# The order of work in a first attention: copies, norms, stores, half loads, and three blocks of the next stage

**Profile.** How to read it: one execution, slowest core, us unless ns; L and a number is a source line. 1 busy time by engine, 2 the same in 40 slices (tenths; PEclk the granted TensorE clock), 3 DMA queues, 4 the chain that set the end, 5 groups by cost and what they waited for, 6 DMA issues and landing times.

```text
span 1670.2 us, 27336 instructions; the slowest of 8 cores (1656.2 to 1670.2 us)
## 1 busy us (share of the span) xinstructions
PE 1500.4 (90%) x8850; PEld 756.3 (45%) x8904; DVE 1142.0 (68%) x2081; ACT 962.1 (58%) x1331; POOL 271.9 (16%) x311
## 2 busy tenths in 40 slices
PE   2687888756899999999998999999799999999999
PEld 1333444322344444444446666666534444444444
DVE  3555668867677777777755666665677777777774
ACT  4786987667555555555545455444346464646453
POOL 1011111101112222222201111111211212121210
PEclk9888998878899999999999999999999999999999
DMA  9988868545335555555255555564533434343423
GB/s 170 247 291 255 279 190 227 177 164 196 82 83 126 101 126 101 127 101 120 39 129 130 118 136 130 123 136 109 172 89 69 103 69 102 72 99 74 98 40 100
DMA packets 282650, 221.35 MB, mean 133 GB/s; under 512 B 240512, under 2 KB 240912, under 8 KB 280464
## 3 DMA queue, kind: packets, MB, share of 16 engines
q1 hardware_dynamic: 270288, 190.78, 43.8%
q0 software_dynamic: 12224, 28.84, 8.6%
HBM read 147.22 MB, written 31.46 MB: 107 GB/s over the span
## 4 chain that ended last, share of the span: by engine, by line
PE 70%; DVE 8%; ACT 8%; DMA 7%; issue 6%; SPq 1%; DVEq 0%; POOL 0%; ACTq 0%; POOLq 0%
PE pb L792 24%; PE pb L813 17%; PE pb L866 6%; PE pbf L813 5%; PE pb L672 3%; PE pb L728 2%; PE pbf L906 2%; PE pb L906 2%; PE pb L890 2%; DMA xt<-x 2%; DMA r_hbm<-xt 1%; DMA w<-w_t 1%; PE pbf L922 1%; PE pb L922 1%; ACT kfT L1237 1%
## 5 line engine op out<-in xcount | busy, mean ns | idle before, releaser
L792 PE MATMUL pb<-w,xqT 128*128 128x512 fp8e4 x2048 | 451.7, 381 | 8.7 <-DVE hbuf L1583 6.7
L813 PE MATMUL pb<-w,hqT 128*128 128x512 fp8e4 x1504 | 405.4, 379 | 0.0
L792 PEld LDWEIGHTS pb<-w,xqT 128*128 128x128 bf16 x2048 | 199.5, 98 | 258.1 <-issue 25.5
L1182 ACT ACTIVATE hbuf<-hbuf 128x1024 f32<-128x1024 f32 x128 | 135.2, 1056 | 293.4 <-DVE hbuf L1583 289.5
L813 PEld LDWEIGHTS pb<-w,hqT 128*128 128x128 bf16 x1504 | 147.1, 98 | 177.5
L813 PE MATMUL pbf<-w,hqT 128*128 128x512 fp8e4 x480 | 181.9, 379 | 0.0
L1176 ACT ACTIVATE hq<-hq,cst 128x1024 bf16<-128x1024 f16 x128 | 136.6, 1137 | 64.2 <-DVE hq L1616 64.2
L1187 ACT ACTIVATE sqjunk<-hbuf 128x1024 fp8e4<-128x1024 f32 x128 | 135.3, 1057 | 12.3 <-ACT hbuf L1182 0.7
L1583 DVE SCALAR_TENSOR_TENSOR hbuf<-pb,fx,b1r 128x512 f32<-128x512 f32 x128 | 94.2, 748 | 57.2 <-PE pb L792 54.1
L1583 DVE SCALAR_TENSOR_TENSOR hbuf<-pb,warena 128x512 f32<-128x512 f32 x128 | 94.0, 748 | 51.8 <-PE pb L792 48.3
L866 PE MATMUL pb<-xnT,warena 128*128 128x256 bf16 x1024 | 118.0, 275 | 2.8 <-DVE am L1687 2.8
(11 more groups left out here) (251 smaller groups left out, 2274.4 us busy)
## 6 DMA issues: line engine op xcount, KB each, us to landing
w<-w_t SPq DMA_DIRECT2D x32, 1024.0 KB, 10.5
xt<-r_hbm SPq DMA_DIRECT2D x52, 512.0 KB, 4.5
w<-w_t SPq DMA_DIRECT2D x35, 512.0 KB, 6.9
r_hbm<-xt SPq DMA_DIRECT2D x24, 512.0 KB, 3.0
stage<-w_t SPq DMA_DIRECT2D x23, 512.0 KB, 6.1
y<-xt SPq DMA_DIRECT2D x15, 512.0 KB, 3.2
r_hbm<-xt POOLq DMA_DIRECT2D x8, 512.0 KB, 9.6
xt<-x POOLq DMA_DIRECT2D x8, 512.0 KB, 9.2
```

What stands on the lines that cost most here:

```text
L792: m = e.matmul(pb[cb % 4][:], xqT[n % 2][:, 128 * ic:128 * ic + 128], W8[:, 4096 * cb + 512 * ic:4096 * cb + 512 * ic + 512], start=(ic == ...
L813: m = e.matmul(m2_bank(n, oh), hqT[:, 128 * hc:128 * hc + 128], W8[:, o:o + 512], start=(hc == 0), stop=(hc == 31))
L1182: e.activation(hj, hj, Act.Gelu).then_inc(S["a_gl"], 1)
```

**Timings so far.**

| what | value |
|---|---|
| time, median of 3 | 1670.01 us (1667.65 to 1670.76) |
| profiled execution | 1671.29 us, span of its slowest core 1670.2 us |
| spans of the 8 cores | 1656.2 to 1670.2 us |
| TensorE matmuls busy | 1500.4 us (90%) |
| VectorE busy | 1142.0 us (68%) |
| ScalarE busy | 962.1 us (58%) |
| GpSimd busy | 271.9 us (16%) |
| chain that ended last | PE 70%, DVE 8%, ACT 8%, DMA 7%, issue 6% |

**Computes.**

```
x = x + attn_a(layernorm(x))     # time mixing with a decaying state
x = x + ffn(layernorm(x))        # two linear layers, weights ternary
x = x + attn_b(layernorm(x))     # linear attention with features
x = x + ffn(layernorm(x))        # the same feed-forward weights

attn_a(x):
  x_prev = x shifted by one position
  k = (x * mix_k + x_prev * (1 - mix_k)) @ Wk.T        # v and r alike
  state: num = sa + exp(u + k) * v;  den = sb + max(sum(exp(u + k)), 1e-6)
         sa = ew * sa + exp(k) * v;  sb = ew * sb + sum(exp(k))      # 16 heads
  out = (sigmoid(r) * num / den) @ Wo.T

ffn(x): h = gelu(bitlinear(x, w1)); return bitlinear(h, w2)
bitlinear(x, w): rmsnorm(x), 8 bit rounding by row, w -> {-1, 0, 1} by mean(|w|)
```

**Patch.**

- The half tiles use their slots in another order. The first three go into the stage buffer, and are loaded as soon as the constants held there have been used; the next six wait for the single whole tile that lay in their slot, where the first of all waited for all 32.
- The exponentials of the second decay matrix (`em`) come after the second pair of norms. From the second turn on, the norm of the odd tile is put off into the next turn on VectorE, ScalarE and GpSimd; the even one stays.
- Stores and loads of tiles have their own places in GpSimd's list, some ahead of `guard`.
- On TensorE the transposes of the next two tiles come after `output(2 * gg - 1)`.
- On VectorE `weighted`, `ternary`, `difference`, `residual`, `mix`, `quotient` and `gate` change places; on ScalarE `tanh_r(gg, 2)` and `(gg, 3)` follow `quant(gg, 5)`.
- The first feed-forward tile is normed, quantised and turned earlier in the last turn, and three of its eight hidden blocks run ahead of `g_transposes(15)` and `output(15)`.

The diff, cut (slot names and HALF_LATE, which follow from the new order of slots, are left out):

```diff
     def half_slot(i):
-        k = (8, 9, 10, 11, 12, 13, -1, -2, -3)[i % 9] if i < 27 else HALF_LATE[i - 27]
+        k = (-1, -2, -3, 8, 9, 10, 12, 11, 13)[i % 9] if i < 27 else HALF_LATE[i - 27]
...
     def load_half(e, i):
         if i == 0:
-            e.wait_ge(S["a_wq"], 32)
+            e.wait_ge(S["v_cst"], 4)
+        if 3 <= i < 9:
+            e.wait_ge(S["a_wq"], (26, 26, 27, 28, 31, 32)[i - 3])
...
     def attn_a_dma(e):
-        e.dma_start(out=xs(0), in_=xv_[:, 0, :]).then_inc(S["d_x0"], 16)
+        for t in (0, 1):
+            e.dma_start(out=xs(t), in_=xv_[:, t, :]).then_inc(S["d_x%d" % t], 16)
...
-        e.dma_start(out=xs(1), in_=xv_[:, 1, :]).then_inc(S["d_x1"], 16)
...
             if gg == 8:
-                x_turn(e, 0)
...
+            if gg == 7:
+                x_turn(e, 0)
...
GpSimd, attn_a_gpsimd:
         for gg in range(8):
+            if gg == 1:
+                a_root(e, 5)
+                store(0)
+            if 1 < gg < 6:
+                load(2 * gg + 4)
             guard(2 * gg)
+            if 1 < gg < 7:
+                a_root(e, 2 * gg + 3)
             guard(2 * gg + 1)
+            if 0 < gg < 7:
+                store(2 * gg - 1)
             if gg == 1:
-                exchange(0)
-            if gg:
-                exchange(2 * gg - 1)
+                load(6)
+            if 0 < gg < 6:
+                load(2 * gg + 5)
             if gg < 6:
                 a_root(e, 2 * gg + 4)
-                a_root(e, 2 * gg + 5)
-            if gg:
-                exchange(2 * gg)
+            if gg == 7:
+                x_roots(e, 0, 0)
+            if 0 < gg < 6:
+                store(2 * gg)
...
TensorE, attn_a_tensor:
             if gg:
                 g_transposes(2 * gg - 1)
-            if gg < 7:
-                x_transposes(2 * gg + 2)
-                x_transposes(2 * gg + 3)
+            else:
+                x_transposes(2)
+                x_transposes(3)
...
                 output(2 * gg - 1)
                 if gg in (3, 4):
                     wsum(gg - 3)
+                if gg < 7:
+                    x_transposes(2 * gg + 2)
+                    x_transposes(2 * gg + 3)
                 e.wait_ge(S["v_mr"], gg + 1)
...
+        for u in a_order[-5:]:
+            a_evacuated(e, *u)
+        for cb in range(3):
+            hidden_block(e, 0, cb)
         g_transposes(15)
         output(15)
...
ScalarE, attn_a_scalar:
-        for h in range(16):
-            e.activation(em[:, 128 * h:128 * h + 128], lags[:, 128:256], Act.Exp, scale=nlam[:, h:h + 1])
...
         for gg in range(8):
-            if gg < 7:
-                norm(2 * gg + 2)
-                norm(2 * gg + 3)
+            if gg == 0:
+                norm(2)
+                norm(3)
             for j in range(4):
                 exp_k(gg, j)
             if gg == 0:
+                for h in range(16):
+                    e.activation(em[:, 128 * h:128 * h + 128], lags[:, 128:256], Act.Exp, scale=nlam[:, h:h + 1])
...
                 product(0, 2, "a_pr", "p_r")
+            if 0 < gg < 7:
+                norm(2 * gg + 2)
             quant(gg, 0)
+            if 0 < gg < 7:
+                norm(2 * gg + 3)
...
+            if gg == 7:
+                x_quant(e, 0)
+                x_whole(e, 0)
+            quant(gg, 5)
             tanh_r(gg, 2)
             tanh_r(gg, 3)
-            quant(gg, 5)
             g_evac(2 * gg)
...
VectorE, attn_a_vector:
         for gg in range(8):
+            if gg == 1:
+                residual(0)
             if gg:
                 quotient(gg - 1, 1)
                 gate(gg - 1, 1)
-            if gg == 1:
-                residual(0)
...
+            if gg == 1:
+                norm(5)
+            elif 0 < gg < 7:
+                norm(2 * gg + 3)
             key_sums(gg, 0)
...
-            ternary(gg, 0)
             weighted(gg, 0)
             weighted(gg, 1)
+            ternary(gg, 0)
...
             key_sums(gg, 1)
+            if gg:
+                residual(2 * gg - 1)
+            ternary(gg, 1)
             if gg < 7:
                 difference(gg + 1)
-            ternary(gg, 1)
-            if gg:
-                residual(2 * gg - 1)
...
+            quotient(gg, 0)
+            gate(gg, 0)
...
             if gg < 7:
                 mix(gg + 1, g["xk"], "a_pk", "v_mk")
...
-            quotient(gg, 0)
-            gate(gg, 0)
...
             if gg < 6:
                 norm(2 * gg + 4)
-                norm(2 * gg + 5)
```

More of the change, by code:

```diff
@@ L106 @@
          ("fx", [128, 96], F32), ("sqjunk", [128, C], FP8)]
-HALF_LATE = (8, 9, 10, 11, 12, 13, -1, -2, -3, 10, 11, 12, 13, -1, -2, -3, 12, 13, 14, 15, -1, -2, -3, 13, 14, 15, -1,
-             16, 17, -2, 18, 19, -3, -1, -2, 16, 17)
+HALF_LATE = (-1, -2, -3, 8, 9, 10, 11, 12, 13, -1, -2, -3, 10, 11, 12, 13, -1, -2, -3, 12, 13, 14, 15, -1, -2, -3, 14,
+             15, -1, 16, 17, 18, 19, -2, -3, -1, 16)
 NDH = ((0, 6), (6, 11), (11, 16))
@@ L259, in half_slot @@
     def half_slot(i):
-        k = (8, 9, 10, 11, 12, 13, -1, -2, -3)[i % 9] if i < 27 else HALF_LATE[i - 27]
-        return ("d_su%d" % (-1 - k) if k < 0 else "d_sw%d" % (k - 16) if k > 15 else "d_st%d" % (k - 8)), k
+        k = (-1, -2, -3, 8, 9, 10, 12, 11, 13)[i % 9] if i < 27 else HALF_LATE[i - 27]
+        return ("d_su%d" % (-1 - k) if k < 0 else "d_sw%d" % (k - 16) if k > 15 else "d_st%d" % (4, 7, 5, 2, 6, 3, 0, 1)[k - 8]), k
     def half_buf(i):
@@ L548, in store, with load @@
             e.dma_start(out=r1v[:, t, :], in_=xa(t)).then_inc(S["d_r%d" % (t % 6)], 16)
[L550 to L556, removed]
+        def load(t):
+            k = t % 6
+            e.wait_ge(S["d_r%d" % k], 16 * (t // 6))
+            e.dma_start(out=xa(t), in_=xv_[:, t, :]).then_inc(S["d_y%d" % k], 16)
         def guard(n):
@@ L588, in attn_a_gpsimd @@
                                 op=Alu.mult).then_inc(S["g_sb"], 1)
-        x_roots(e, 0, 0)
     def attn_b_gpsimd(e):
@@ L831, in ffn_tensor @@
                 e.wait_ge(S["d_xt"], 16 * n + 16)
-                for cb in range(2 if n == 16 else 0, 8):
+                for cb in range({0: 3, 16: 2}.get(n, 0), 8):
                     hidden_block(e, n, cb)
@@ L1118, in attn_a_scalar @@
         e.activation(g["pw"][:], past, Act.Exp, scale=hs[:, 3:4]).then_inc(S["a_dec"], 1)
-        for h in range(16):
-            e.activation(em[:, 128 * h:128 * h + 128], lags[:, 128:256], Act.Exp, scale=nlam[:, h:h + 1])
-        for ci in range(2):
-            e.activation(g["left"][:, 16 * ci:16 * ci + 16], nlam, Act.Exp, scale=left[:, ci:ci + 1])
-        e.activation(hs[:, 4:5], hs[:, 3:4], Act.Exp, scale=256.0).then_inc(S["a_dec"], 1)
         for gg in range(8):
-            if gg < 7:
-                norm(2 * gg + 2)
-                norm(2 * gg + 3)
+            if gg == 0:
+                norm(2)
+                norm(3)
             for j in range(4):
@@ L1130, in attn_a_scalar @@
             if gg == 0:
+                for h in range(16):
+                    e.activation(em[:, 128 * h:128 * h + 128], lags[:, 128:256], Act.Exp, scale=nlam[:, h:h + 1])
+                for ci in range(2):
+                    e.activation(g["left"][:, 16 * ci:16 * ci + 16], nlam, Act.Exp, scale=left[:, ci:ci + 1])
+                e.activation(hs[:, 4:5], hs[:, 3:4], Act.Exp, scale=256.0).then_inc(S["a_dec"], 1)
                 product(0, 2, "a_pr", "p_r")
+            if 0 < gg < 7:
+                norm(2 * gg + 2)
             quant(gg, 0)
+            if 0 < gg < 7:
+                norm(2 * gg + 3)
             if gg < 7:
@@ L1152, in attn_a_scalar @@
             quant(gg, 6)
-            if gg == 7:
-                x_quant(e, 0)
-                x_whole(e, 0)
             quant(gg, 7)
@@ L1308, in ternary @@
                     e.wait_ge(S[half_slot(i)[0]], half_count(i))
+                    if half_done(i)[1] == 1:
+                        e.wait_ge(S["a_wq"], 32)
                     if half_done(i)[1] > 1:
@@ L1464, in attn_a_vector @@
                 g_evac(2 * gg - 1)
-            ternary(gg, 0)
+            if gg == 1:
+                norm_shift(5)
+            elif 0 < gg < 7:
+                norm_shift(2 * gg + 3)
             weighted(gg, 0)
             weighted(gg, 1)
+            ternary(gg, 0)
             if gg in (3, 4):
@@ L1478, in attn_a_vector @@
             ternary(gg, 2)
+            if gg == 0:
+                weighted(0, 2)
+                weighted(0, 3)
             if gg == 7:
@@ L1482, in attn_a_vector @@
                 x_stats(e, 0, step, after)
+                x_center(e, 0, step, after)
+            quotient(gg, 0)
+            gate(gg, 0)
+            if gg == 7:
+                x_scale(e, 0, step, after)
             if gg < 7:
                 mix(gg + 1, g["xk"], "a_pk", "v_mk")
+            if gg:
+                weighted(gg, 2)
+                weighted(gg, 3)
             ternary(gg, 3)
-            quotient(gg, 0)
```

(18 more changed lines are left out.)

**Predicted.** TensorE is over 95% busy from about 420 us, so only the first attention's waits could shrink. Gains of 12, 4, 4, 8 and 4 us sum to 32, taken as 30: 1640 us expected, 1616 to 1666.

**Outcome.** New time over old: 1.0103, so slower.

The changed kernel takes 1688.35 us (median of 4 runs) against 1668.83 us (median of 4 runs of the kernel before beside it). The ratio is 1.0103, with a 95% interval of 1.0089 to 1.0117: slower by some 17 us. (Ratios here are over undisturbed runs; one run of the changed kernel, at 1741.63 us, had a die at a lower granted clock.) The profiled execution took 1683.4 us, the span of its slowest core is 1682.4 us, and the cores lie between 1671.7 and 1682.4 us.

A forecast was written before the change was run, and what follows sets the result against it.

The forecast's parts named there:

- fewer waits for the gate's copy: First attention: nine half loads issued earlier remove perhaps a third of the copy waits, 12 us, and 4 us of the gate's.
- The second pair of norms ahead of the mask exponentials: Start of first attention: mask exponentials moved behind the second norms give back about 4 of 6.0 us of TensorE's wait.
- Earlier stores and loads with the odd norm put off: First attention: early store and load, odd norm put off to the next turn, take about 8 us of residual waits.
- Three blocks ahead of the last output: Wait before the last turn: three blocks of eight matmuls, 9.1 us of work, fill it; about half won, 4 us.
- The way to the other side: Transposes behind the odd output lose 2 us in each of six turns, early loads compete: 1682 us; slower, chance 0.10.

**Why the prediction was wrong.**

The prediction was 1640 us (1616 to 1666), faster by 30 us; the kernel took 1688.35 us, 1.0103 times as long as before.

**The main cause** is one new wait in the last turn of the first attention (a turn is timed here from one of ScalarE's copies of the gate out of PSUM to the next; the output projection reads that copy). A half tile of weights that ScalarE needs (half 55) was given the slot of a half tile that VectorE reads (half 50), and on VectorE 8.1 us of other work (391.8 to 399.9 us) were put ahead of that reading. The load went out at 402.23 us, and ScalarE, which runs its list in order, stood for 10.97 us; behind it the gate's copy came at 420.69 us, TensorE waited 22.5 us for it, and the last turn took 59.7 us in place of 44.2 (medians of the cores). With seven slot numbers changed so that half 55 no longer follows half 50, the kernel took 1.0021 of the time before, in place of 1.0103. With the slots left and VectorE's reading of half 50 put ahead of the new work, the wait fell to 0.7 us on one core (8.4 us there in the changed kernel) and the time to 1.0055 (1.0029 to 1.0082). Single cores say the same: those with a mean granted clock of 0.955 or more took 1677.9 us in the changed kernel (median), 1661.7 in the kernel before, 1668.2 with the other slots and 1668.8 with VectorE's step moved, so this wait is 9 to 10 of some 16 us.

**The rest of the last turn.** On the slowest cores of the two profiles it grew by 17.2 us (43.61 to 60.86). ScalarE's waits for half tiles and for VectorE, from 375 us to the gate's copy, grew from 8.0 us (5.4 and 2.6) to 22.3 us (8.7, 11.0 and 2.6). The two quantising steps of the first feed-forward tile, which now stand ahead of the gate's copy, are 2.4 us (412.77 to 415.14). That makes 16.7 of 17.2 us. The 8.7 us are a wait for VectorE that the change brought (half 49 behind half 46); it stays with the other slots, at 7.5 us. No run took it away.

**The step that failed: fewer waits for the gate's copy.** The prediction took nine half loads that go out earlier, and counted 12 us less of waiting for the copy and 4 us less for the gate. The first half tile's load does go out at 195.9 us in place of 220.0, and in turns 5 and 6 ScalarE's waits for half tiles fell from 19.6 to 7.8 us (sums of the medians over the cores). But the turns did not get shorter by it (46.8 and 54.0 us, before 45.7 and 53.9): ScalarE waited there 5.4 us for the late transposes and 1.8 us for VectorE instead. And the order of the slots is one chain to the end, and its tail was not followed: in the last turn the waits for half tiles rose from 8.1 to 18.5 us. TensorE's waits for the gate's copy went from 40.2 us (36.3 and 3.9, in two kinds of bank) to 79.1 us (71.2 and 7.9). The direct waits for the gate did go.

**The second pair of norms ahead of the mask exponentials, 4 us.** Nothing of this came, and hardly any could. ScalarE's second norms, on the slowest core of the kernel before and then of the changed one:

```profile
47.97 2.37 ACT L1066 ACTIVATE axln<-xt,ax 128x1024 bf16<-128x1024 f32 x2 [0.80 <-DVE ax L1339]
...
43.08 2.37 ACT L1082 ACTIVATE axln<-xt,ax 128x1024 bf16<-128x1024 f32 x2 [9.13 <-DVE ax L1361]
```

Already in the kernel before ScalarE was done with the exponentials 0.80 us ahead of these norms (0.76 to 0.80 us on all cores) and waited for VectorE. In the changed kernel the exponentials went out of the way (they start after the norms, 47.3 us), and the norms still waited for VectorE. Its second tile came by a load of x of 24.79 us, which is on the chain, and its work on the first decay matrix (37.23 to 42.86 us) stands ahead of its last step for these norms. The wait of TensorE for them rose from 6.0 to 9.2 us. The first pair did start earlier, since its second tile is loaded ahead of the small constants (first transposes at 16.1 in place of 24.0 us), which the prediction had not counted. But the first output then stood 2.4 to 6.4 us for its weights, and started no earlier than before (76.5 to 79.4 us, before 76.9 to 79.0): the weights' load, which went out 12.4 us earlier and landed no earlier, sets the end of this part, and not the norms.

**Earlier stores and loads with the odd norm put off, 8 us.** Turn 2, where the kernel before waited for a store of 14.76 us and a load of 9.97 us, went from 52.1 to 45.9 us, and the chain of the changed kernel from 100 to 170 us holds no transfer of a tile: 6.2 us won. But putting off the odd norm has a price that the sum left out. In turns 3 and 4 it costs 5.4 and 3.5 us, since the norms come later and the transposes with them, and ScalarE's copy of x slips 5.6 us behind. With the norms and transposes put back from the fourth turn of the list on, turns 3 and 4 fell to 41.9 and 43.9 us, and the kernel to 1.0052.

**Three blocks ahead of the last output, 4 us.** This term held. With the blocks put back the kernel took 1.0117 (1.0098 to 1.0135) in place of 1.0103 (1.0089 to 1.0117), so they are not the cause of the loss. These times of the slowest core do not tell what the blocks win; the spans of the cores with a granted clock of 0.955 or more do: a median of 1683.4 us with the blocks put back and 1677.9 with them ahead, 5.5 us.

**The way to the other side.** The prediction named late transposes behind the odd output, 2 us in each of six turns, and 1682 us. That cost is real: in each of turns 1 to 6 ScalarE waits 2.3 to 3.8 us (medians of the cores) for late transposes, and the kernel before has no such wait. In turns 3 and 4 it shows in the time, and in turns 5 and 6 the fewer waits for half tiles make up for it. That early loads hold up the tile transfers is not seen: these landed in 4.8 and 6.1 us (median) in place of 9.6 and 9.2. Of the two costs that runs undid, this is the smaller (5.2 us by single cores, against 9.7). The larger one, the last turn, was not seen.

With both costs undone the kernel took 1.0001 (0.9978 to 1.0025) of the time before: what is then won in turn 2 and by the blocks goes into what is left of the last turn, 49.7 for 44.2 us, into turn 1, and into turns 3 to 6, which take 187.2 us for 181.8 (sums of the medians). In turn 5 ScalarE's waits for half tiles are 8.3 us there in place of 6.3, and in turn 6 they are 7.6 us with 7.7 us for VectorE's reading of a half tile, in place of 13.3 (medians of the cores). No run undid these, nor the loss of turn 1.

**What to carry to other kernels.**

When buffers are shared by two engines that each run a fixed list, a new order on one of them is a new order of the other's loads: for every buffer, look up who held it last, and where in that engine's list the release now stands. Price the last turn of a pipeline by itself, as the work that was moved in to fill its wait is also put ahead of what the wait was for. A wait that ends in one long piece, as 22.5 us in one of six, is traced back step by step before a sum of small gains is believed.

**What was not expected of the hardware.**

GpSimd's stores of the same 512 KB landed in 4.8 us (median of 8) in place of 9.6, and its loads in 6.1 in place of 9.2; the bytes of the whole kernel, 221.35 MB, are the same. They go out at other times and beside other transfers; no run tells which of the two counts. The 2 MB load of the output weights went out 12.4 us earlier and landed at about the same time, 66.1 us after its issue in place of 54.4; the DMA engines' busy share from 20 to 77 us was 1.01 to 1.07 in both kernels. And pairs of neighbouring cores alone can have a lower granted clock: in one execution, with one VectorE step moved, cores 2 and 3 had 0.948 and 0.947, the others 0.958 to 0.963, and the last of the pair ended 11 us after the slowest of the other six (1681.4 and 1670.4 us). In other executions it was cores 0 and 1, or 4 and 5, or 6 and 7.
